# Reordering the table stage of a two-layer frequency-gated kernel: x loaded after the bases, squares behind their evictions, the squared scale one step later

## The edit

SyncE waits for the bases before the first load of x, and issues load j+2 in step j, from j = 0, in place of load j+1 from j = 1. ScalarE's step becomes four evictions of block j, squares(j), scale2(j-2), roots(j-1). VectorE's step becomes evictions of j, newton(j-1), count(j+1), with count(0) and the setup behind the first evictions. TensorE's and GpSimd's lists stay as they are, and so does every operation's work.

```diff
--- before.py
+++ after.py
@@ -204,7 +204,7 @@
 
         a_count, n_act = {}, 0
         for j in range(TBLOCKS + 2):
-            for x, i, steps in (("scale2", j - 2, 1), ("sq", j, 2), ("root", j - 1, 4)):
+            for x, i, steps in (("sq", j, 2), ("scale2", j - 2, 1), ("root", j - 1, 4)):
                 if 0 <= i < TBLOCKS:
                     n_act += steps
                     a_count[x, i] = n_act
@@ -258,6 +258,7 @@
             sp.dma_start(kmsign, d["km_sign"]).then_inc(km_in, 16)
             sp.dma_start(wbasis, d["wbasis"]).then_inc(wb_in, 16)
             sp.dma_start(hbasis, d["hbasis"]).then_inc(wb_in, 16)
+            sp.wait_ge(wb_in, 32)
             load_x(0)
             load_x(1)
             sp.dma_start(raw, d["biases"].rearrange("o (a c) -> o a c", a=3)).then_inc(consts_in, 16)
@@ -270,8 +271,8 @@
                     sp.dma_start(s["b_parts"][0:3, :], parts[:, :, :, :].rearrange("p k a c -> p k (a c)")).then_inc(placed, 16)
                 if j < TBLOCKS:
                     store_b(j)
-                if 1 <= j <= PARTS - NIMG:
-                    load_x(j + NIMG - 1)
+                if j + NIMG < PARTS:
+                    load_x(j + NIMG)
                 if j == TBLOCKS:
 
                     sp.wait_ge(counted, PARTS * XC)
@@ -315,10 +316,10 @@
                 act.activation(out, in_, f, **kw).then_inc(act_t, 1)
                 k[0] += 1
 
-            def take(j, chunks):
+            def take(j):
                 if j >= TA:
                     act.wait_ge(a_out[j % TA], (j // TA) * 16)
-                for c in chunks:
+                for c in range(TCH):
                     n = j * TCH + c
                     act.wait_ge(pe_t, n + 1)
                     act.activation(chunk(atab[j % TA], c), products(n, 0), ACT.Copy).then_inc(ev_a, 1)
@@ -357,20 +358,16 @@
                 act.wait_ge(pe_w, n + 1)
                 act.activation(flat(kmw[:, n * TW:(n + 1) * TW, :]), weighted(n), ACT.Copy).then_inc(kw_a, 1)
             act.wait_ge(setup_steps, SETUP_FIRST)
-            take(0, range(TCH))
             for j in range(TBLOCKS + 2):
+                if j < TBLOCKS:
+                    take(j)
+                    squares(j)
                 if 2 <= j:
                     scale2(j - 2)
                 if j == TBLOCKS + 1:
                     stats.scalar(act)
-                if j + 1 < TBLOCKS:
-                    take(j + 1, range(TCH - 1))
-                if j < TBLOCKS:
-                    squares(j)
                 if 1 <= j <= TBLOCKS:
                     roots(j - 1)
-                if j + 1 < TBLOCKS:
-                    take(j + 1, range(TCH - 1, TCH))
             assert k[0] == n_act
 
         @block.vector
@@ -420,12 +417,10 @@
             for n in range(1, TBW // TW, 2):
                 v.wait_ge(pe_w, n + 1)
                 v.tensor_copy(flat(kmw[:, n * TW:(n + 1) * TW, :]), weighted(n)).then_inc(kw_v, 1)
-            take(0)
             for j in range(TBLOCKS):
-                if j + 1 < TBLOCKS:
-                    take(j + 1)
-                count(j)
+                take(j)
                 if j == 0:
+                    count(0)
                     v.wait_ge(consts_in, 64)
                     setup(v.tensor_scalar(raw[:, 0, :], raw[:, 0, :], 2.0, None, ALU.add))
                     setup(v.tensor_copy(parts[:, 0, :, :], raw))
@@ -435,8 +430,10 @@
                     setup(v.tensor_copy(parts[:, 2, :, :], raw))
                     setup(v.tensor_scalar(s["nident"][:, :], s["ident"][:, :], -1.0, None, ALU.mult))
                     assert n_setup[0] == SETUP
-                if j >= 1:
+                else:
                     newton(j - 1)
+                if j + 1 < TBLOCKS:
+                    count(j + 1)
 
             def last_block():
                 j = TBLOCKS - 1
```

## What the kernel has to compute

```python
# x: (16, 128, 128, 128); A_real, A_imag, B_real, B_imag: (64, 7, 7)
def _gn(v, G=32, eps=1e-5):            # group norm: mean and variance of all of x per group
    ...
A_f = _pad_and_fft(A_real, A_imag, h, w, k)     # (64, 128, 128), complex
B_f = _pad_and_fft(B_real, B_imag, h, w, k)
Ar, Ai = (A_ri[..., :c], A_ri[..., c:])
mag = jnp.sqrt(Ar ** 2 + Ai ** 2 + 1e-08)
scale = 0.95 * jax.nn.sigmoid(mag) / (mag + 1e-08)
Ar = Ar * scale
Ai = Ai * scale
...
def step(h_state, _):                  # 16 times, done in closed form in the kernel
    h_r, h_i = h_state
    Ah_r = Ar * h_r - Ai * h_i
    Ah_i = Ar * h_i + Ai * h_r
    return ((fg_r * Ah_r + inp_r, fg_i * Ah_i + inp_i), None)
```

## Baseline

| | before |
|---|---|
| median of 3 runs | 1268.95 us (1265.71 to 1270.67) |
| the profiled execution's own time | 1267.22 us |
| its span, slowest core (7) | 1265.4 us; cores 1252.8 to 1265.4 |
| mean granted TensorE clock, core 7 | 0.935 |
| busy share over the whole span | PE 83%, VectorE 79%, ScalarE 61%, GpSimd 33% |
| table stage | from 0 to about 162 us |
| one step of it (block), four of them alike | 15.03 us |

### One profiled run, no edit

How to read it: one execution, slowest core, us unless ns; L and a number is a source line. 1 busy time by engine, 2 the same in 40 slices (tenths; PEclk the granted TensorE clock), 3 DMA queues, 4 the chain that set the end, 5 groups by cost and what they waited for, 6 DMA issues and landing times. The chain is left out here.

```text
span 1265.4 us, 12222 instructions; the slowest of 8 cores (1252.8 to 1265.4 us)
## 1 busy us (share of the span) xinstructions
PE 1046.3 (83%) x4146; PEld 634.7 (50%) x4146; DVE 1000.7 (79%) x1416; ACT 769.8 (61%) x868; POOL 419.1 (33%) x355
## 2 busy tenths in 40 slices
PE   6764059989898898989898989842999999987996
PEld 3321036556565556555555656511454444437896
DVE  2876749999999999999999999943678888753443
ACT  1677655767666767677676766610467666774442
POOL 0366532231313131322213131301344444424775
PEclk9967579999999999999999999975899999997998
DMA  7699750332253143521533224029678777517997
GB/s 202 225 282 306 266 159 17 98 110 96 92 176 94 55 140 108 160 84 43 178 101 112 92 90 145 17 77 192 153 174 187 183 175 174 147 44 181 318 325 241
DMA packets 123612, 190.36 MB, mean 150 GB/s; under 512 B 3890, under 2 KB 96972, under 8 KB 117406
## 3 DMA queue, kind: packets, MB, share of 16 engines
q1 hardware_dynamic: 123550, 189.58, 52.0%
HBM read 117.47 MB, written 72.09 MB: 150 GB/s over the span
## 5 line engine op out<-in xcount | busy, mean ns | idle before, releaser
L1013 PE MATMUL pC<-xn,tp 112*128 112x512 f32 x512 | 232.7, 608 | 0.0
L848 POOL TENSOR_TENSOR tmp<-fi 128x512 f32<-128x512 f32 x32 | 40.8, 1274 | 496.3 <-DVE n L827 467.4
L1198 POOL TENSOR_SCALAR xn<-xg,rstd_x,nmr_x 112x1024 f32<-112x1024 f32 (+1 forms) x128 | 105.9, 846 | 199.7 <-PE pC L1013 114.8
L1013 PEld LDWEIGHTS pC<-xn,tp 112*128 112x128 f32 x512 | 96.0, 194 | 108.3 <-issue 105.3
L635 PE MATMUL pZ<-n,nident 128*128 128x512 f32 x192 | 97.3, 616 | 59.5 <-DVE n L826 57.2
L724 ACT ACTIVATE tmp<-tmp 128x512 f32<-128x512 f32 x128 | 77.1, 626 | 99.1 <-POOL tmp L851 98.0
L606 PE MATMUL pZ<-first,xnT 128*128 128x256 f32 x512 | 134.6, 386 | 0.0
L1167 DVE TENSOR_TENSOR hs<-zt,pC 64x512 f32<-64x512 f32 x128 | 86.8, 678 | 30.3 <-ACT zt L1058 27.7
L606 PEld LDWEIGHTS pZ<-first,xnT 128*128 128x128 f32 x512 | 99.6, 194 | 19.9 <-issue 0.6
L1058 ACT ACTIVATE zt<-pC 64x512 f32<-64x512 f32 x128 | 75.9, 593 | 52.7 <-PE pC L1013 44.7
L704 ACT ACTIVATE fi<-pZ 128x1024 f32<-128x1024 f32 x64 | 65.6, 1025 | 69.0 <-PE pZ L606 68.2
(11 more groups left out here) (147 smaller groups left out, 2289.9 us busy)
## 6 DMA issues: line engine op xcount, KB each, us to landing
xg<-x SPq DMA_DIRECT2D x32, 896.0 KB, 8.0
stage<-tabs SPq DMA_DIRECT2D x16, 1280.0 KB, 9.6
stage<-in_x SPq DMA_DIRECT2D x8, 2048.0 KB, 16.8
stage<-in_x SPq DMA_DIRECT2D x16, 1024.0 KB, 11.7
x<-ot SPq DMA_DIRECT2D x8, 2048.0 KB
x1t<-x1n SPq DMA_DIRECT2D x32, 512.0 KB, 10.4
out_y<-x1t SPq DMA_DIRECT2D x32, 512.0 KB, 8.1
tp<-in_taps SPq DMA_DIRECT2D x32, 448.0 KB, 4.8
```

The source lines that it names most:

```text
L1013: last = pe.matmul(pC[c // 2 % NPS][:, c % 2, :, :], tp[g % NTP][:, cc, dist, :], xn[g % 2][:, cc, :, :, dist:dist + K], start=dist == 0, ...
L1198: p.tensor_scalar(view(dst[:, 0, b, 0, to:to + 1], [K + 1, BLK], [BLK * B * (K + 1), CG], [1, k1 - k0]), src[:, :, b, :, k0:k1], rstd[0:KI ...
```

## Measured

The kernel now needs 0.61% less time.

| | before | after |
|---|---|---|
| median | 1269.14 us | 1259.84 us |
| ratio after to before, 95% interval | | 0.9939 (0.9923 to 0.9954) |
| profiled execution, its own time | 1267.22 us | 1265.12 us |
| its slowest core's span | 1265.4 us (core 7) | 1263.2 us (core 4) |
| layer 0's first operation on ScalarE, median of the eight cores | 163.6 us | 155.6 us |

The account below looks back on a forecast made before the run. The table stage, the first 162 us, was taken as held by ScalarE and VectorE waiting on each other, then by late PSUM evictions. 5.7 us from start and last steps plus 2 from loads: 1268.95 - 7.7, predicted 1261 us, range 1251 to 1270.

Parts of the forecast that it names:

- The first tanh: Start of the table stage: tanh no longer behind evictions and the second block's wait, chain forward by about 3 us.
- The circle: Table-stage steps: ScalarE's squared scale waits 3.33 us for VectorE, which waits for tanh; wait goes, mean step still 14.9 us.
- The last steps: End of the table stage: these steps evict nothing and so keep another 3 us of gain.
- TensorE's clock: TensorE's blocks in the table stage: 16 matmuls take about 7 us, twice that at half clock; 10.4 us taken.
- the prediction's way to 1271 us: Table stage: TensorE, idle longer, stays at half clock, block 13.7 us, mean step 16.5; any slower result had 0.10.
- Loading x after the bases: Start of the table stage: frees TensorE's first matmul, which waits until 11.11 us for the bases, by perhaps 2 us.
- The DMA engines: Table-stage steps: full at 311 GB/s, they leave little room below a mean step of 13.1 us.
- All of it reaches the end: After the table stage: nearly all of the 7.7 us is carried to the end, layer 0 following behind a barrier.

## Looking back

### Why the prediction was right, and which of its terms were off

The prediction was 1261 us, 7.7 us less than before, with the gain at the start and almost none in the steps; 1259.84 us were measured against 1269.14. What made the kernel faster is the new order of ScalarE's list: with it, and VectorE's list as before, the stage is 12.5 us shorter (layer 0 begins at 151.1 us in place of 163.6). VectorE's new list gives 4.5 us of that back, which leaves 8.0 us (155.6). These are readings of the stage; in the whole time the two kernels can't be told apart (0.9915 and 0.9939 of the time before, with intervals that overlap). SyncE's new order of issuing the loads of x was in both and was never taken out alone; before the change and after it no engine waited for such a load.

- **The first tanh comes sooner.** ScalarE's tanh of block 0 is what VectorE's first scale, and so the whole chain of blocks, stands behind. The prediction gave this about 3 us; it is 5.15 us from the first matmul on (39.67 to 34.52 us on core 7), so the term was too small. The rows of ScalarE on core 7 show it, before:

```profile
41.47 0.60 ACT L324 ACTIVATE atab<-pt 128x512 f32<-128x512 f32 x1 [1.12 <-PE pt L303]
41.97 1.05 ACT L315 ACTIVATE q<-atab 128x1024 f32<-128x1024 f32 x1
...
49.74 1.04 ACT L315 ACTIVATE sg<-mag 128x1024 f32<-128x1024 f32 x1
```

and after:

```profile
35.51 0.60 ACT L325 ACTIVATE atab<-pt 128x512 f32<-128x512 f32 x1 [1.12 <-PE pt L304]
36.14 1.06 ACT L316 ACTIVATE q<-atab 128x1024 f32<-128x1024 f32 x1
...
43.92 1.04 ACT L316 ACTIVATE sg<-mag 128x1024 f32<-128x1024 f32 x1
```

ScalarE had evicted three chunks of block 2, at TensorE's pace of 1.72 us a chunk, before the second squares and the first tanh. Now the squares stand behind block 1's evictions, and start at 36.14 us in place of 41.97. With the squared scale back at the head of the step this gain stayed in full (first tanh at 44.0 us), and with VectorE's old list too (43.5 us).

- **The circle is broken, but little is gained in the steps.** Before the change ScalarE's squared scale waited 3.3 us a step for the three operations by which VectorE makes the scale, and these wait for ScalarE's tanh. The prediction had this wait go, and return as a wait for TensorE, whose PSUM VectorE now frees late: steps between 11.7 and about 18 us, mean 14.9 against 15.03. Measured were 11.7 to 18.0 us, mean of six 14.75 against 15.26; the four that took 15.03 us each before take 14.56 in the mean on core 7. The mechanism was right, down to TensorE's start some 9 us after tanh (9.3 us at 71.11). With the squared scale put back at the head of the step the mean was 15.72, so taking its wait away is worth 1 us a step and not 3.3. With VectorE's evictions moved ahead of its 4.84 us of statistics the mean was 12.85 and the kernel took 0.9852 of the time before, so the late evictions cost 1.9 us a step.

- **The last steps kept nothing.** The prediction had 3 us kept by the last steps, which evict nothing. This term was wrong: those steps are as long as before, within 0.3 us (13.3 against 13.6, and 11.7 in both). Of the 3.2 us gained over six steps on core 7, 2.9 lie in the first five (75.1 us against 78.0).

- **TensorE's clock is a part of it.** The prediction took 10.4 us for a block, between 7 us at full clock and twice that. On core 7 the blocks took 7.1 to 10.4 us. The windows view of a block after 2.83 us of idle, of the next, after 9.77 us, in its first and its second part, and of the first part of the one after that, begun after 2.96 us (granted clock before the DMA share):

```profile
54.00:61.50 7.50, 7.11 (x16) 2.96 (x16) 1.88 (x4) 7.44 (x8) 4.67 (x2) 1.00 0.85 285
71.00:75.00 4.00, 3.89 (x5) 1.83 (x6) 3.14 (x4) 2.68 (x4) 3.98 (x2) 0.50 0.67 251
...
77.00:82.00 5.00, 4.12 (x10) 1.52 (x8) 4.96 (x8) 2.01 (x4) 3.34 (x2) 1.00 0.95 258
84.00:90.00 6.00, 5.92 (x7) 2.52 (x8) 1.72 (x3) 5.94 (x6) 4.66 (x2) 0.50 1.02 325
```

A block begun at 0.50, the 1.2 GHz level, gets to 1.00, 2.4 GHz, while it runs. The length of the idle time alone doesn't say at which level a block begins: of two that followed idle times of 2.83 and 2.96 us one took 7.11 us and the other 10.35. No block stayed at half throughout, which was the prediction's way to 1271 us, at 13.7 us a block; the longest on any core took 10.98. The Trainium skill's page "TensorE: Matmul & The Clock Gate" (Part 1: The HAM clock gate) says that the array idles at 1.2 GHz and is given 2.4 GHz after sustained work; these rows agree.

- **Loading x after the bases was over-sized.** The prediction gave it 2 us. The bases arrived 0.7 us earlier (median of the cores 10.24 to 9.56 us), and with the wait taken out again they came at 9.92 us and the kernel took 1258.88 us. The term is about 0.4 us, below the 2 us by which the cores of one run differ. That the sum came out near is in part luck: the load term was too large, the first tanh too small, and 3 us were put to the last steps where the steps before them gained about as much. 2 + 5.7 was forecast, 0.7 + 8.3 measured on core 7.

- **The DMA engines did not hold the steps.** The prediction said that, full at 311 GB/s, they leave little room below a step of about 13 us. In steps of 12.85 us, with VectorE's evictions ahead of its statistics, they moved 325 GB/s, with a share (0.98) no higher than the 1.01 of a 15-us step before, and no wait of that stretch on core 7 was for a load or a store. So a share near 1 was no limit at 13 us; no run has a shorter mean step, and how much room is left below is open.

- **All of it reaches the end.** From layer 0's first operation to the end it took 1098.3 us before and 1099.6 after (medians of the cores), less than the cores differ.

### What to carry to other kernels

When a wait in a circle of engines is taken away, follow the engine that then comes back early through its next buffer: the wait is worth only what the second-latest condition leaves (here 1 us a step of 3.8). An eviction that frees PSUM should stand ahead of work on the same engine that nothing waits for soon; here statistics in front of it cost 1.9 us a step. And a change with several parts is to be judged part by part: one list made the gain, the other gave some back, and holding x behind the bases did nothing that could be told from the spread of the cores.

### What the runs showed of the hardware

VectorE's operation on two SBUF inputs of 128x1024 f32 (the first of the three that make the scale) takes 1.21 to 1.23 us alone and 2.4 to 2.6 us when it begins about 0.9 us into GpSimd's addition of the same size (2.08 us when it begins 1.36 us into it): in the kernel that evicts before the statistics it began 0.91 us into it, at 94.24 us, and ended 1.09 us after its end at 95.69. That is nearly one whole operation behind the other, while GpSimd's own 2.36 us didn't grow, and VectorE's evictions from PSUM beside GpSimd's multiplications kept their 0.62 us each. It lengthens those three operations by 1.3 us in each such step. The Trainium skill's page "SBUF — State Buffer" (SBUF: two separate sides) says that a VectorE operation with two SBUF inputs and a GpSimd operation that reads SBUF lock a shared pair of ports for a whole instruction, and that the later one fully blocks; these rows agree.

In the profiled run of the changed kernel cores 4 and 5 had a granted clock between the two levels while TensorE worked without a break. The windows view of core 4 and of core 7 of the same die, in the same stretch:

```profile
26.00:32.00 6.00, 6.00 (x13) 2.54 (x12) 4.51 (x8) 3.68 (x5) 1.11 (x1) 0.81 0.39 156
```

```profile
26.00:32.00 6.00, 6.00 (x16) 2.65 (x15) 4.04 (x7) 3.68 (x5) 0.65 (x1) 1.00 0.59 223
```

Core 4 made 13 matmuls where core 7 made 16, its chunks came every 2.10 us in place of 1.72, its steps took 15.3 us in the mean in place of 14.7, and its layer 0 began at 160.15 us in place of 155.50. The Trainium skill's page "TensorE: Matmul & The Clock Gate" (Part 1, Seeing it yourself) names a limit of peak current that takes a whole die to 13/16 of the clock. The 0.81 agrees with that figure; that cores of the same die kept 1.00 does not agree with the whole die, and the measurement decides.
